# A transformer layer with routed experts: all but two chunks of the preparation become jobs between the blocks of scores

**Profiler page.** How to read it: one execution, slowest core, us unless ns; L and a number is a source line. 1 busy time by engine, 2 the same in 40 slices (tenths; PEclk the granted TensorE clock), 3 DMA queues, 4 the chain that set the end, 5 groups by cost and what they waited for, 6 DMA issues and landing times.

```text
span 653.8 us, 10647 instructions
## 1 busy us (share of the span) xinstructions
PE 583.8 (89%) x4002; PEld 252.9 (39%) x4002; DVE 490.2 (75%) x1009; ACT 373.1 (57%) x520; POOL 130.4 (20%) x127
## 2 busy tenths in 40 slices
PE   2738765888889999999999999999999999999996
PEld 1425421344444334434344334434434443433332
DVE  6969669799967878788877877887787878788100
ACT  1536610111246666666666666676767666766896
POOL 6648524771000000000000000000000000057630
PEclk9868757999999999999999999999999999999999
DMA  4978769210000001210120012101200000011130
GB/s 126 157 159 205 226 210 233 73 54 8 13 8 16 14 15 37 67 36 18 45 71 24 15 45 66 33 18 58 65 14 15 13 17 18 11 37 49 51 110 21
DMA packets 49605, 40.40 MB, mean 62 GB/s; under 512 B 6963, under 2 KB 42291, under 8 KB 49555
## 3 DMA queue, kind: packets, MB, share of 16 engines
q1 hardware_dynamic: 47507, 35.50, 21.9%
q0 software_dynamic: 2048, 4.23, 2.3%
HBM read 23.35 MB, written 16.07 MB: 60 GB/s over the span
## 4 chain that ended last, share of the span: by engine, by line
PE 72%; DVE 16%; issue 4%; ACT 4%; DMA 1%; SPq 1%; POOL 1%; DVEq 0%; ACTq 0%
PE PS L965 20%; PE PS L808 18%; PE PS L950 15%; DVE MXP L647 6%; PE PS L920 5%; PE PS L915 4%; PE PS L883 3%; ACT U L543 2%; PE PS L925 2%; PE PS L935 1%; DVE U L728 1%; DVE U L727 1%; DVE U L635 1%; PE PS L849 1%; DVE U L593 1%
## 5 line engine op out<-in xcount | busy, mean ns | idle before, releaser
L647 DVE TENSOR_REDUCE MXP<-PS 128x1 f32<-128x512 f32 x512 | 336.6, 688 | 94.2 <-PE PS L808 93.7
L543 ACT ACTIVATE U<-PS 128x1024 f32<-128x1024 f32 x256 | 252.3, 1022 | 88.2 <-PE PS L950 82.3
L808 PE MATMUL PS<-KS,QS 96*128 96x512 bf16 x512 | 196.4, 392 | 23.7 <-DVE MXP L647 20.7
L965 PE MATMUL PS<-U 128*32 128x256 f32 x2048 | 159.4, 390 | 0.4 <-ACT U L543 0.4
L950 PE MATMUL PS<-QS,KS 99*128 99x512 bf16 x512 | 151.0, 379 | 1.5 <-ACT U L543 0.9
L808 PEld LDWEIGHTS PS<-KS,QS 96*128 96x128 bf16 x512 | 49.5, 97 | 140.6 <-DVE MXP L647 91.6
L441 POOL COPY U<-VALL 128x544 f32 (+1 forms) x8 | 5.3, 668 | 413.7 <-PE PS L965 413.7
L965 PEld LDWEIGHTS PS<-U 128*32 128x32 f32 x2048 | 42.3, 108 | 79.2 <-issue 73.4
L950 PEld LDWEIGHTS PS<-QS,KS 99*128 99x128 bf16 x512 | 47.6, 98 | 60.8 <-issue 15.0
L565 ACT ACTIVATE U<-PS 128x512 f32<-128x512 f32 x16 | 9.6, 597 | 60.1 <-PE PS L883 60.1
L524 ACT ACTIVATE U<-PS 128x256 f32<-128x256 f32 x41 | 15.7, 384 | 48.7 <-PE PS L925 48.7
(11 more groups left out here) (110 smaller groups left out, 502.9 us busy)
## 6 DMA issues: line engine op xcount, KB each, us to landing
split_scr<-U SPq DMA_DIRECT2D x16, 384.0 KB, 3.8
QS<-split_scr SPq DMA_DIRECT2D x12, 256.0 KB, 6.5
KS<-split_scr SPq DMA_DIRECT2D x12, 256.0 KB, 6.9
QS<-split_scr SPq DMA_DIRECT2D x24, 128.0 KB, 2.6
KS<-split_scr SPq DMA_DIRECT2D x24, 128.0 KB, 2.6
slot_x<-ZER SPq DMA_DIRECT2D x1, 2795.0 KB, 23.8
U<-slot_x SPq DMA_DIRECT2D x43, 65.0 KB, 1.8
slot_y<-U SPq DMA_DIRECT2D x41, 64.0 KB, 1.5
```

The costliest lines, as they stand in the source:

```text
L543: nc.scalar.activation(PR[:, (v % 2) * 2 + hp], PS[:, 2 * hp:2 * hp + 2, :], ACT.Exp, scale=SCALE).then_inc(p_done, 1)
L647: nc.vector.tensor_reduce(MXP[:, slot, row, j % 2:j % 2 + 1], PS[:, 4 + j % 2, :], AX.X, ALU.max).then_inc(a_max, 1)
L808: mm(PS[:, 4 + kh, :], QS[0:KR, par, head, qt * P:(qt + 1) * P], KS[0:KR, par, head, kh * CH:(kh + 1) * CH], start=True, stop=True).then_i ...
L965: last = mm(PS[j * VM:(j + 1) * VM, 6, q], VST[:, g, kt, j, :], PR[:, (u % 2) * 2 + j // 2, j % 2, q], start=(kt == 0 and part == 0), stop ...
```

**Starting point.**

| what | value |
|---|---|
| median of the runs | 654.89 us |
| profiled execution | 655.52 us, span 653.8 us |
| PE busy | 583.8 us (89%) |
| VectorE busy | 490.2 us (75%) |
| ScalarE busy | 373.1 us (57%) |
| GpSimd busy | 130.4 us (20%) |
| VectorE row maxima, L647, x512 | mean 688 ns |
| exponentials, L543, x256 | mean 1022 ns |
| first exponentials of attention on the chain | start at 186.86 us |

**Computes.**

```python
# x: (4, 1024, 128); 8 heads of 16; R = 32; 8 experts of 256; all fp32
def attn(xn):
    q, k, v = (lowrank(xn_heads, U, V, b) for each of q, k, v)   # t = xh V, then t U + b, per head
    a = softmax(einsum('bqhd,bkhd->bhqk', q, k) / 4.0)
    return einsum('bhqk,bkhd->bqhd', a, v)
def ffn(h):
    xf = layernorm(h) * ln_w + ln_b
    logits = xf @ router_w
    top, score = argmax(logits), sigmoid(max(logits))
    xe = xf * score                                     # one expert for each row
    routed = (silu(xe @ gate_w[top]) * (xe @ up_w[top])) @ down_w[top]
    shared = (silu(xf @ sh_gate) * (xf @ sh_up)) @ sh_down
    return h + routed + shared
xn = layernorm(x)
out = x + attn(xn) + ffn(xn)
```

**Patch.** Only the two chunks of the first batch (rows 0 to 1023) are normalized, projected and split before the first block. Then 48 gaps (LEAD) hold blocks of scores alone with jobs among them: the transposes of all normalized rows, the router's logits and the ranks. The 128 units of attention follow, with one block in each gap until all 512 are done. The projections of chunks 2 to 7 ("x", "q", "k", "v") and the shared expert ("gate", "up", "down") become jobs in bank 7 as well, beside the tiles, outputs and maxima. Maxima are handed over in 16 halves instead of 8. There are 39 tiles of routed rows instead of 41. GpSimd takes the second normalization, most of the first, the residual sums and the splitting of the maxima. Blocks, scores and values keep their shapes.

```diff
+    LEAD = 48
+    def place(n, kind, k):
+        while n in taken:
+            n += 1
+        taken[n], AT[kind, k] = (kind, k), n
+        return n
+    for i in range(NHALF_G):
+        place(BPH * i - 12, "nm", i)
+    for j in range(NHALF_G - 1):
+        place(BPH * (j + 1) + 5, "out", j)
...
+    for c in range(NCH):
+        place(3 * c - LEAD + 2, "z", c)
+    ROUTE = place(-22, "lg", 0) + 1
+    RANK = place(ROUTE + 8, "rank", 0) + 1
+    TILE0, TILE_STEP = 80, 9.0
+    for k in range(NS + 1):
+        n = place(TILE0 + int(k * TILE_STEP), "yx", k)
+        if k < NS:
+            n = place(n + 2, "gu", k)
+            place(n + 3, "ht", k)
+    for c, n in zip(range(2, NCH), (-8, 14, 112, 134, 240, 262)):
+        n = place(n, "x", c)
+        n = place(n + 3, "q", c)
+        n = place(n + 3, "k", c)
+        place(max(n + 3, (c // 2 - 1) * 4 * NU // B + 3 if c >= 4 else 0), "v", c)
+    for c in range(NCH):
+        n = 40 + 52 * c
+        for i in range(IC):
+            n = place(n, "gate", c * IC + i) + 4
+            n = place(n, "up", c * IC + i) + 4
+        place(n, "down", c)
...
+            def write_job(kind, k):
+                if kind is None:
+                    return
+                ix = IX[kind, k]
+                if ix == 0:
+                    pe.wait_ge(v_ev, 2)
+                else:
+                    pe.wait_ge(misc_read, ix)
...
+                if kind in ("gate", "up"):
...
+                    last = mm(PS[:, 7, :], SHGU[:, j * P:(j + 1) * P], XFT[:, c * CH:(c + 1) * CH], start=True, stop=True)
...
+            for n in range(-LEAD, NGAP + 1):
+                v, gap = divmod(n, 4)
+                if n == 0:
+                    pe.wait_ge(ones_in, 16)
+                    scores(0, 0)
+                    scores(0, 1)
+                if n + LEAD < NBLK:
+                    block_of_scores(n + LEAD)
+                if 0 <= n < NGAP:
+                    if gap < 2:
+                        scores(v + 1, gap)
+                    else:
+                        values(v, gap - 2)
+                write_job(*job(n))
```

More of the change, by code:

```diff
@@ L77, in build_kernel @@
[L77 to L87, removed]
+    NGRP, NBUF = B * G, 3
@@ new lines, in build_kernel @@
+    for c in range(NCH):
[4 more added lines that the diff above has]
+        place(n, "down", c)
+    IX = {taken[n]: i for i, n in enumerate(sorted(taken))}
+    LOW_AT = {AT["k", c] + 8: c for c in range(2, NCH)}
+    PARTS_AT = {AT["k", c] + 14: c for c in range(2, NCH)}
+    XN_AT = {max(AT["x", c] - 8, -LEAD + 8 * c): c for c in range(2, NCH)}
+    PIECE_AT = {}
+    for g in range(2, NGRP):
+        first = max(AT["k", g // G * 2 + 1] + 18 + 24 * (g % G), 4 * UPG * (g - 2) + 2)
+        assert first + 24 <= 4 * UPG * g - LEAD, (g, first)
+        for piece in range(2 * NSLOT):
+            PIECE_AT[first + 2 * piece] = (g, piece)
@@ L89, in build_kernel @@
+    SCATTER = RANK + 18
+    GATHER = AT["yx", NS] + 8
+    ADD = GATHER + NT + 4
+    OUTS_BEFORE_ADD = len([j for j in range(NHALF_G) if AT["out", j] + 2 <= ADD])
     split_scr = nc.dram_tensor("split_scr", [2, NPART, D, B * S], BF16, kind="Internal").ap()
[L90 removed]
+    slot_x = nc.dram_tensor("slot_x", [NS * P, ROW], F32, kind="Internal").ap()
     slot_y = nc.dram_tensor("slot_y", [NS * P, D], F32, kind="Internal").ap()
@@ L199, in build_kernel @@
+        group_in = [sem(f"group_in{s}") for s in range(NBUF)]
+        gate_th, tile_th = sem("gate_th"), sem("tile_th")
+        mxl_done, tanh_done, oh_done, place_done, score_done, tile_expert = (sem(n) for n in (
+            "mxl_done", "tanh_done", "oh_done", "place_done", "score_done", "tile_expert"))
         zero_out, scat_out = sem("zero_out"), sem("scat_out")
@@ L201, in build_kernel, with job, outs_before, half_of @@
         ys_out = [sem(f"ys_out{s}") for s in range(2)]
-        tile_th, tile_h = sem("tile_th"), sem("tile_h")
         yg_in, routed_add = sem("yg_in"), sem("routed_add")
-        a_ps, a_max, nm_done, nm_in = (sem(n) for n in ("a_ps", "a_max", "nm_done", "nm_in"))
+        a_ps, a_max, max_done, nm_done, nm_in = (sem(n) for n in ("a_ps", "a_max", "max_done", "nm_done", "nm_in"))
         misc_ps, misc_read = sem("misc_ps"), sem("misc_read")
         s_ps, p_done, pv_done, o_ev, o_done = (sem(n) for n in ("s_ps", "p_done", "pv_done", "o_ev", "o_done"))
-        ones_in, vst_done, out_stored = sem("ones_in"), sem("vst_done"), sem("out_stored")
+        ones_in, out_stored = sem("ones_in"), sem("out_stored")
         block = ctx.enter_context(nc.Block())
[L210 to L227, removed]
+        N_W, N_W2, N_W3 = 12, 3, 2 + IC
+        N_GROUP = 2 * NSLOT
+        def job(n):
+            return taken.get(n, (None, None))
+        def outs_before(c):
+            found = [j for j in range(NHALF_G) if j // 4 * 2 + j % 2 == c and AT["out", j] < AT["down", c]]
+            return max(found) + 1 if found else 0
+        def half_of(j):
+            return j // 4, j // 2 % 2, j % 2
         class Steps:
@@ L253, in _ @@
[L253 to L262, removed]
+            for c in range(NCH):
+                t = slice(c * TC, (c + 1) * TC)
+                sp.dma_start(RES[:, t, :], x_t[:, t, :]).then_inc(x_in[c], 16)
@@ new lines, in _ @@
+            sp.wait_ge(pre_out, 16 * 4)
+            for piece in range(N_GROUP):
+                load_piece(0, piece)
+            sp.wait_ge(consts, 2)
+            rows = slot_x.rearrange("(p a) d -> p a d", p=P)
+            whole = NS // ZROWS * ZROWS
+            sp.dma_start(rows[:, 0:whole, :].rearrange("p (n a) d -> p n (a d)", a=ZROWS),
+                         ZSRC.unsqueeze(1).to_broadcast([P, NS // ZROWS, ZROWS * ROW])).then_inc(zero_out, 16)
+            sp.dma_start(rows[:, whole:NS, :].rearrange("p a d -> p (a d)"),
+                         ZSRC[:, 0:(NS - whole) * ROW]).then_inc(zero_out, 16)
@@ new lines, in _, with load_rows @@
+            for piece in range(N_GROUP):
+                load_piece(1, piece)
+            sp.dma_start(SHGU[:, 0:I], sh_gate).then_inc(w2_in, 16)
+            sp.dma_start(SHGU[:, I:2 * I], sh_up).then_inc(w2_in, 16)
+            sp.dma_start(SHD[:, :, :], sh_down.rearrange("(c p) d -> p c d", p=P)).then_inc(w2_in, 16)
+            def load_rows(k):
+                sp.dma_start(XS[:, k % 2, :], slot_x[ds(k * P, P), :]).then_inc(xs_in[k % 2], 16)
+            for n in range(-LEAD, NGAP + 1):
+                kind, k = job(n - 2)
+                if kind == "nm":
+                    sp.wait_ge(misc_read, IX["nm", k] + 1)
+                    b, g, qh = half_of(k)
+                    for a in range(NPART):
+                        sp.dma_start(QS[KR + a:KR + a + 1, k // 2 % NBUF, :, qh * CH:(qh + 1) * CH],
+                                     NMT[a * HG:(a + 1) * HG, :]).then_inc(nm_in, 16)
+                    if k == 0:
+                        sp.dma_start(WGU[:, :, 0:I], gate_w.rearrange("e d i -> d e i")).then_inc(w3_in, 16)
+                        sp.dma_start(WGU[:, :, I:2 * I], up_w.rearrange("e d i -> d e i")).then_inc(w3_in, 16)
+                        for c in range(IC):
+                            sp.dma_start(WD[:, :, c, :],
+                                         down_w[:, c * P:(c + 1) * P, :].rearrange("e p d -> p e d")).then_inc(w3_in, 16)
+                if kind == "gu" and k + 2 < NS:
+                    sp.wait_ge(misc_read, IX["gu", k] + 1)
+                    load_rows(k + 2)
+                if kind == "yx" and k:
+                    sp.wait_ge(misc_read, IX["yx", k] + 1)
+                    sp.dma_start(slot_y[(k - 1) * P:k * P, :], YS[:, (k - 1) % 2, :]).then_inc(ys_out[(k - 1) % 2], 16)
+                if n == AT["yx", 0] - 4:
+                    sp.wait_ge(scat_out, 16 * NT)
+                    load_rows(0)
+                    load_rows(1)
+                if n in PARTS_AT:
+                    c = PARTS_AT[n]
+                    sp.wait_ge(parts_done, c - 1)
+                    for k in range(2):
+                        store_parts(c, k, parts_out)
+                if n in PIECE_AT:
+                    g, piece = PIECE_AT[n]
+                    if piece == 0:
+                        sp.wait_ge(parts_out, 32 * 2 * (g // G))
+                        if g >= NBUF:
+                            sp.wait_ge(s_ps, 2 * UPG * (g - NBUF + 1))
+                    load_piece(g, piece)
@@ new lines, in normalize, with normalize_twice, residual @@
+            def normalize(c, a, dst):
+                pool.wait_ge(rstd_done, c + 1)
+                for j in range(TC):
+                    last = nc.gpsimd.tensor_scalar(dst(j), RES[:, c * TC + j, :], MV[:, c, j, 0:1], RSTD[:, c, a, j:j + 1],
+                                                   ALU.subtract, ALU.mult)
+                return last
+            def normalize_twice(c):
+                normalize(c, 1, lambda j: ZALL[:, c * TC + j, 0:D]).then_inc(z_done, 1)
+            def residual(c):
```

(282 more changed lines are left out.)

909 lines of the change are left out of this document (335 added, 574 removed).

**Effect.** Change in run time: +12.7%.

The changed kernel takes 738.42 us (median of 4 runs, 737.10 to 739.54), the kernel before in the same comparison 654.97 us. The ratio is 1.1275, with a 95% interval of 1.125 to 1.1299. The profiled execution took 737.56 us, with a span of 735.8 us.

The account below looks back on a forecast made before the run. PE was taken to bound the loop: 90 us saved ahead of attention and about 71 us added to the loop give about 636 us without new waits; 28 us of waits for bank 7 make 664 us, range 632 to 694.

Parts of the forecast that it names:

- PE is the limit of the loop: Attention loop before the change: PE bounds it, busy 118.94 of 120 us at full clock, VectorE 94.79.
- a job placed one gap behind another holds up PE and everything behind it: Bank 7 in the loop: each added job waits until the one before is read; 28 us in all.
- about 0.4 us per added job: Loop: waiting for bank 7 over some 75 added jobs, put at 28 us, which cancels the gain.
- The rows that it rested on: Tile's gate and up matmul at 405.07, last reader ended at 407.88, almost three gaps later.
- The loop without new waits: Loop: added matmuls, transposes, values, blocks and maxima jobs make it about 71 us longer.
- The stretch ahead of the first exponential: Before attention: shortened from 187 to 97 us, some 45 of loading, then 48 gaps paced by VectorE.
- the strongest way to the other side: Loop: readers keep up, jobs fall into free gaps, about 636 us; faster was given 0.40.
- a gain of 19 us: Whole kernel before new waits: 90 us taken away ahead of attention, about 71 us added to the loop.
- The maxima's wait for small GpSimd steps: Row maxima: they now also wait for a chain of small GpSimd steps; no size given.

**Why the prediction was right in direction and wrong in size.**

The forecast was slower, 664 us with a range of 632 to 694; the kernel took 738.42 us.

The main cause of the slowdown is the distance between jobs in PSUM bank 7 (a job is a few matmuls into that bank, read by ScalarE or VectorE; a gap is PE's work from one block of scores to the next). In the changed kernel 82 of the 210 jobs of the loop come one gap behind another job, whose readers are often not done by then, and PE stands still: 53.1 us ahead of these 82, against 4.6 us ahead of the other jobs; 13.8 us more are waits for GpSimd. With the same matmuls and the same readers, and no job closer than two gaps (below, the spread-out kernel), it took 669.13 us and not 738.42. The loop, from first to last exponential, went from 618.4 to 545.7 us. These 72.7 us are 63.0 us less idle time of PE (73.9 against 10.9) and 9.7 us less busy time (544.5 against 534.8). The mirror holds too: in the kernel before, the last stage of each tile pulled up to one gap behind the stage before it, and nothing else, cost 53.7 us (707.47 against 653.80), with 47.1 us of PE idle time ahead of exactly those 39 jobs.

A job that waits holds up what stands behind it in PE's order: behind the down projection that waited until 311.72 us, a block of scores, which needs nothing of bank 7, started only at 313.61, and VectorE stood 2.36 us for it. The PSUM — Partial Sum Buffer page of the Trainium skill, section Engine vs sequencer instructions, states that matmuls start and complete in program order; the trace agrees, with that block as one case.

Point by point:

- That PE is the limit of the loop was right. With the jobs two gaps apart PE is busy 534.8 of 545.7 us, and at a granted clock of 1.00.
- That a job placed one gap behind another holds up PE and everything behind it was the right mechanism. Its size is the step that failed: "about 0.4 us per added job", 28 us. The close jobs have 53.1 us of idle time ahead of them, 0.65 us each over 82, and with the waits for GpSimd and the half clock the placement took 72.7 us of the loop. The 0.4 us were taken from no row, and 75 jobs at 0.4 us are 30 us, not 28. The sum should have gone over pairs, since a job pushed in between two stages of a tile that stand two gaps apart makes two close pairs, and over what stands in front: 1.14 us behind the gate and up matmuls of a tile ("gu"), 0.9 us behind the shared expert's jobs or an output, about 0.2 us behind the others. The rows that it rested on had the largest of these: from the start of gu at 405.07 to the end of its reading at 407.88 is 2.81 us; gu itself takes 1.02 us and a gap without a job about 0.77 us (3.07 us for four), which leaves about 1.0 us for PE to stand.
- The loop without new waits was put at 71 us longer. It measured 86.3 us longer (545.7 against 459.4), of which 80.7 us is PE busy time. The stretch ahead of the first exponential was put at 97 us; it measured 106.6, with the clock granted at 0.50 between 45 and 100 us, where PE did blocks, transposes and the router's logits between waits for VectorE. The stretch behind the last exponential grew too, which the sum did not have: 10.8 us in the changed kernel and 13.9 in the spread-out one, against 7.5 before; in the spread-out kernel GpSimd sums routed rows there until 661.9 us, when the last exponential started at 654.2. Of the 74 us between forecast and measurement, 44.7 are thus the waits and their half clock (72.7 against 28), 15.3 the loop without them, 9.6 the stretch ahead and 3.3 the stretch behind.
- So the strongest way to the other side, 636 us if the jobs fall into free gaps, was wrong as well: with the jobs spread the kernel is still 2.5% slower than before. The forecast had the waits cancel a gain of 19 us; there was no such gain, so that it called the direction right is in part luck. What leaves the preparation (78 us earlier start of the loop) comes back in the loop (86 us longer, 81 of them PE's busy time). The stretch ahead of the loop seemed slack because PE idled 59.6 us in it, but only 15.6 us of that went away with the change.
- The maxima's wait for small GpSimd steps was named without a price. It has 13.8 us of idle time in the changed kernel in three waits, the longest 8.3 us, behind indirect stores and loads that stand ahead of these steps in GpSimd's order. This is a second cause, apart from the distance of the jobs. In the spread-out kernel it is gone as well: its list of loads begins 16 gaps later, and the last maxima come as early as before. So how much of the 72.7 us would have come back from it alone is not separated.

Half clock in the loop is a second-order loss of the waits, those for GpSimd above all. The granted clock was 0.50 (1.2 GHz) from 130.4 to 137 us and from 697 to 707 us, at waits for GpSimd of 4.2 and 8.3 us, and from 318 to 321.2 us, behind three waits for the bank of 0.8 to 1.2 us each. PE was busy for 13.9 us in these three stretches. Over the changed loop the clock averaged 0.98, and 1.00 (2.4 GHz) in the spread-out kernel.

**What to carry to other kernels.**

Where an engine that works in order serves jobs through one buffer, price each job by the pair: the time until the buffer's last reader is done, less the time until the next job is reached. Filling every free slot is no gain when the buffer is not free: here PE idled 53 us ahead of 82 jobs one slot apart, and 11 us in the whole loop with the jobs at least two slots apart. A wait that is named but not priced is a term put at nothing; here it was 13.8 us. Before moving work out of a stage because its main engine idles there, see how much of that idle time leaves with the work; here 15.6 of 80 us did.

**What the runs showed of the hardware that was not expected.**

Taking work from PE cost clock here. With the shared expert's matmuls cut to 16 columns, in a kernel with the jobs two gaps apart, PE caught up with GpSimd and stood for 3.66 us, and the granted clock was then 0.50 for the ten microseconds from 165 to 175 us; it stood again for 1.69 us until 597.98, and the clock was 0.50 from 600 to 619 us. With the full matmuls it was 1.00 in both stretches. The thinned matmuls took 34.7 us less of PE's busy time (17.3 against 52.0), and the run gained 13.8 us.

An indirect load on GpSimd took 0.94 us here and came every 1.25 us (the ones at 698.28 and 699.53 us), longer than the 0.77 us of a gap of the loop. A list of 32 of them, one per gap, fell behind PE, and what stood behind it in GpSimd's order came late: the last maxima were ready for their transposes 8.27 us after PE had reached them.

```profile
698.28 0.94 POOL L471 DMA_INDIRECT ZALL<-slot_y,DSTI  x1 [0.30 <-issue]
699.53 0.94 POOL L471 DMA_INDIRECT ZALL<-slot_y,DSTI  x1 [0.30 <-issue]
...
701.98 0.59 PE L940 MATMUL PS<-IDB,NMP 128*12 128x128 bf16 x4 [8.27 <-POOL NMP L389]
```
